# Mixture of experts by sorted slots: three batches gathered by expert, the fourth through all experts

### Which function is being tuned?

```python
h = x @ W_in + b_in
t = h.reshape(B * S, -1)
probs = softmax(t @ W_gate + b_gate)
topv, topi = top_k(probs, 2)
topv = topv / sum(topv)
route = zeros_like(probs).at[arange(tokens)[:, None], topi].set(topv)   # two of 8 are not zero
mid = relu(einsum('nd,edh->neh', t, W1) + b1)        # 8 experts, 128 -> 512
eout = einsum('neh,ehd->ned', mid, W2) + b2          # 512 -> 128
moe_out = einsum('ne,ned->nd', route, eout)
out = moe_out @ W_out + b_out
```

### What was edited?

For batches 0 to 2 the tokens are sorted by expert. The route step keeps, beside the weights, which expert each token picked first and second (`picks`); prefix sums over tokens, made with small matmuls, give each of the 2048 token-and-pick pairs a slot in a list in which each expert's slots are padded to whole blocks of 256. There are 15 such blocks per batch. Token rows are scattered into the list in DRAM by 16 indirect DMAs of GpSimd, each block is loaded and transposed, its expert's weights come by two indirect DMAs (row numbers are computed on the chip), and its result goes through the output weights, back to DRAM, and is gathered by 16 more indirect DMAs per batch; VectorE adds it to the residual with its share. Batch 3 goes through all 8 experts in two halves of 512 as before. There are 45 sorted blocks and 16 dense ones, each of 4 ups and 4 downs. By the new table the sorted ups lie in cycles 100 to 159, 164 to 223 and 228 to 267 (in the last stretch three ups in two cycles), and the 64 dense ups in cycles 268 to 331. Attention stays in cycles 0 to 255.

```diff
+SORTED = 3
+SLOT = 256
+SBLOCKS = 2 * N // SLOT + E - 1
+NS = SORTED * SBLOCKS
+BLOCKS = NS + (HALVES - FIRST_DENSE) * E
+UPS = BLOCKS * CH
+SORT = dict(count=17, rank=19, slots=20, scatter=24, up=36)
+X1S = 5
+GBUFS = 6
+def batch_start(b):
+    return (b + 1) * 2 * NG * PER
+UP_AT = []
+for b in range(SORTED):
+    pace = 2 if b < SORTED - 1 else 3
+    UP_AT += [batch_start(b) + SORT["up"] + 2 * i // pace for i in range(SBLOCKS * CH)]
+UP_AT += [UP_AT[-1] + 1 + i for i in range(UPS - len(UP_AT))]
+DOWN_AT = [c + DOWN_AFTER for c in UP_AT]
+def w1_cycle(n):
+    if first_of_batch(n) or not is_sorted(n):
+        return UP_AT[CH * n] - 4
+    return UP_AT[CH * n - 3]
+def w2_cycle(n):
+    if n % SBLOCKS < 2 or not is_sorted(n):
+        return UP_AT[CH * n] - 2
+    return UP_AT[CH * n - 5] + 5
...
 def split_by_vector(f):
-    return FIRST_UP + f >= CYCLES
+    return UP_AT[f] >= CYCLES
...
 # TensorE
             def up(f):
-                in_parts(b_bank(("up", f)), w_hi[:, n % 2, w], w_lo[:, n % 2, w], t_hi[:, h % 2, :], t_lo[:, h % 2, :],
+                in_parts(b_bank(("up", f))[:, 0:width(n)], w1[:, n % 2, at:at + P], w1[:, n % 2, DM + at:DM + at + P], x_hi, x_lo,
                          True, True).then_inc(sig("b_filled"), 1)
+            def slots_turn(n):
+                pe.wait_ge(sig(f"xs_loaded{n % 2}"), 16 * (n // 2 + 1))
+                fill_b(("xturn", n))
+                for t in range(2):
+                    m = nc.tensor.transpose(b_bank(("xturn", n))[:, P * t:P * (t + 1)], xs[:, n % 2, t, :], ident[:, :])
+                m.then_inc(sig("b_filled"), 1)
+            def rows(n):
+                for t in range(2):
+                    m = mm(b_bank(("rows", n))[:, P * t:P * (t + 1)], eT[:, n % 2, P * t:P * (t + 1)], wout_g[:, n // SBLOCKS, :], start=True, stop=True)
...
 # ScalarE, at the last down of a sorted block
+                            act_fn(eT[:, n % 2, :], bank(D_BANK)[:, 0:SLOT], ACT.Identity, bias=w2[:, n % 2, 2 * DM + CH:2 * DM + CH + 1].bitcast(F32)).then_inc(sig("e_moved"), 1)
...
 # GpSimd
+            def fetch_w(n, part):
+                ...
+                nc.gpsimd.indirect_dma_start(dst[:, n % 2, :].bitcast(F32), None, src[:, :],
+                                             bass.IndirectOffsetOnAxis(wrow[:, b % 2, j:j + 1], 0)).then_inc(sig(f"w{part + 1}_fetched{n % 2}"), 16)
+            def split_slots(n):
+                pool.wait_ge(sig("b_drained"), B_AT["xturn", n] + 1)
+                ...
+                ch.link(copy(xs_hi[:, n % 2, :], xraw[:, :]))
+                tt(xs_lo[:, n % 2, :], xraw[:, :], xs_hi[:, n % 2, :].bitcast(F32), ALU.subtract).then_inc(sig("xs_split"), 1)
+            def scatter(c):      # three columns in each of six cycles
+                b, cols = scatter_step(c)
+                for col in cols:
+                    ...
+                    nc.gpsimd.indirect_dma_start(xs_dram[b % 2][:, :], bass.IndirectOffsetOnAxis(slots[:, b % 2, col:col + 1], 0),
+                                                 trow[:, col % NT, :], None).then_inc(sig("scattered"), 16)
+            def fetch_rows(c):   # two gathers in each of eight cycles
+                b, t = combine_step(c)
+                for k in range(2):
+                    ...
+                    nc.gpsimd.indirect_dma_start(got[:, i % GBUFS, :], None, es_dram[b % 2][:, :],
+                                                 bass.IndirectOffsetOnAxis(slots[:, b % 2, NT * k + t:NT * k + t + 1], 0)).then_inc(sig(f"got{i % GBUFS}"), 16)
...
             for c in range(-LEAD, LAST):
                 if c >= -4 and (c + 4) % PER == 0 and (c + 4) // PER < UNITS:
                     split_max((c + 4) // PER)
...
+                scatter(c)
+                fetch_rows(c)
+                for n in range(NS):
+                    if c == w1_cycle(n):
+                        fetch_w(n, 0)
+                    if c == w2_cycle(n):
+                        fetch_w(n, 1)
+                for f in UPS_IN[c]:
+                    split_mid(f)
+                for n in range(NS):
+                    if c == turn_cycle(n):
+                        split_slots(n)
...
 # VectorE
+            def combine(c):
+                ...
+                for k in range(2):
+                    dve.wait_ge(sig(f"got{i % GBUFS}"), 16 * (i // GBUFS + 1))
+                    m = stt(at, got[:, i % GBUFS, :], shares[:, b % 2, NT * k + t:NT * k + t + 1], at, ALU.mult, ALU.add)
```

More of the change, by code:

```diff
@@ L39, with first_block, is_sorted, width @@
 HALVES = B * 2
-FIRST_UP = 2 * PER * 2 + 15
-BLOCKS = HALVES * E
-UPS = BLOCKS * CH
 DOWN_AFTER = 3
 MIDS = 6
-LAST = FIRST_UP + UPS + 10
-R = dict(load=1, invert=3, den=4, proj=5, moments=6, norm=7, turn=9, win=10, logits=11, gate=12, rturn=16, b2=17)
+SORTED = 3
+SLOT = 256
+SBLOCKS = 2 * N // SLOT + E - 1
+SLOTS = SBLOCKS * SLOT
+COLS = 2 * NT
+PADC = NT
+FIRST_DENSE = 2 * SORTED
+NS = SORTED * SBLOCKS
[6 more added lines that the diff above has]
+    return (b + 1) * 2 * NG * PER
+def first_block(b):
+    return b * SBLOCKS
+def is_sorted(n):
+    return n < NS
+def width(n):
+    return SLOT if is_sorted(n) else HALF
+UP_AT = []
[4 more added lines that the diff above has]
+DOWN_AT = [c + DOWN_AFTER for c in UP_AT]
+UPS_IN, DOWNS_IN = defaultdict(list), defaultdict(list)
+for f in range(UPS):
+    UPS_IN[UP_AT[f]].append(f)
+    DOWNS_IN[DOWN_AT[f]].append(f)
+LAST = DOWN_AT[-1] + 10
+def first_of_batch(n):
+    return is_sorted(n) and n % SBLOCKS == 0
+def w1_cycle(n):
[6 more added lines that the diff above has]
+    return UP_AT[CH * n - 5] + 5
+def turn_cycle(n):
+    return UP_AT[CH * n] - 4
+def row_cycle(n):
+    return DOWN_AT[CH * n + CH - 1] + 1
+def combine_start(b):
+    return row_cycle(first_block(b + 1) - 1) + 3
+def dense_end(h):
+    return DOWN_AT[CH * (NS + (h - FIRST_DENSE + 1) * E) - 1]
+R = dict(load=1, invert=3, den=4, proj=5, moments=6, norm=7, turn=9, win=10, logits=11, gate=12, trow=12, rturn=16, b2=17)
 def half_start(h):
@@ L74 @@
 for h in range(HALVES):
-    for name in ("den", "proj", "turn", "win", "logits", "rturn", "b2"):
+    names = ("den", "proj", "turn", "win", "logits")
+    names += ("trow",) if h < FIRST_DENSE else ("rturn", "b2")
+    for name in names:
         EXTRA[half_start(h) + R[name]].append(("p_" + name, h))
-    EXTRA[FIRST_UP + DOWN_AFTER + (h + 1) * E * CH + 1].append(("fin", h))
+    if h >= FIRST_DENSE:
+        EXTRA[dense_end(h) + 1].append(("fin", h))
+for b in range(SORTED):
+    EXTRA[batch_start(b) + SORT["rank"]].append(("p_rank", b))
+for n in range(NS):
+    EXTRA[turn_cycle(n)].append(("xturn", n))
+    EXTRA[row_cycle(n)].append(("rows", n))
 def split_by_vector(f):
-    return FIRST_UP + f >= CYCLES
-A_KINDS = ("kpsi", "kphi2", "kout", "p_den", "p_proj", "p_logits", "fin")
+    return UP_AT[f] >= CYCLES
+A_KINDS = ("kpsi", "kphi2", "kout", "p_den", "p_proj", "p_logits", "p_rank", "fin")
 def unit_of_max(c):
@@ L95, in order @@
     scores = unit_of_max(c) is not None or 0 <= c < CYCLES
[L96 to L100, removed]
+    values = [("pv", c - 1)] if 0 <= c - 1 < CYCLES else []
+    first = [("up", f) for f in UPS_IN[c][:1]] + [("down", f) for f in DOWNS_IN[c][:1]]
+    second = [("up", f) for f in UPS_IN[c][1:]] + [("down", f) for f in DOWNS_IN[c][1:]]
     now = [("quad", c, 0)] if scores else []
-    now += experts if experts and scores else values
+    now += first if first and scores else values
     if scores:
         now.append(("quad", c, 1))
-    now += EXTRA[c]
-    now += values if experts and scores else experts
+    if not scores:
+        return now + EXTRA[c] + first + second
+    now += second + EXTRA[c]
+    now += values if first else []
     return now
@@ L300, in split_cycle, with first_stage_over, token_half, scatter_step @@
             return 1 + 5 * e
+        SORT_CONSTS = 2 + 3 + CH + 2 * E - 1 + SBLOCKS + 1
+        def first_stage_over(eng):
+            for r in range(2):
+                eng.wait_ge(sig(f"qk_stored{r}"), 48 * B)
+                eng.wait_ge(sig(f"w_stored{r}"), 16 * E)
+            eng.wait_ge(sig("b_drained"), B_AT["v", B - 1, 1] + 1)
+        def token_half(t):
+            return slice(P * t, P * (t + 1))
+        def scatter_step(c):
+            for b in range(SORTED):
+                i = c - batch_start(b) - SORT["scatter"]
+                if 0 <= 3 * i < COLS:
+                    return b, range(3 * i, min(3 * i + 3, COLS))
+            return None, ()
+        def combine_step(c, delay=0):
+            for b in range(SORTED):
+                i = c - combine_start(b) - delay
+                if 0 <= i < NT:
+                    return b, i
+            return None, None
         block = ctx.enter_context(nc.Block())
@@ L335, in max_rows, with load_route @@
                                  mrows[16 * part:16 * part + 16, w % 2, :]).then_inc(sig(f"max_rows{w % 2}"), 16)
-            def load_route(n):
-                h = n // E
```

(109 more changed lines are left out.)

306 lines of the change are left out of this document (241 added, 65 removed).

### Where does the old version spend its time?

One profiled execution on the slowest core, in us unless ns is written; L12 is line 12 of the kernel. 1 busy time (PEld: TensorE's weight loads), 2 busy tenths in 40 slices (PEclk: granted clock), 3 DMA queues, 4 the chain that ended last, 5 costly groups with the idle time before them and its releaser, 6 DMA issues.

```text
span 1151.1 us, 19207 instructions
## 1 busy us (share of the span) xinstructions
PE 1046.4 (91%) x6248; PEld 500.5 (43%) x6248; DVE 864.2 (75%) x1611; ACT 778.9 (68%) x1438; POOL 647.0 (56%) x817
## 2 busy tenths in 40 slices
PE   4567788889999999999999999999999999999797
PEld 3222222324454444444444445444544454445565
DVE  6866778777787777877778778877887778704797
ACT  2057768667876777778777787778777877785342
POOL 3814376235766566656656666667665666663221
PEclk9568879779999999999999999999999999999899
DMA  4515656505444444344442434243444442334363
GB/s 121 157 42 181 206 167 216 189 33 137 116 132 113 141 122 131 106 119 127 130 125 88 142 107 133 88 141 123 132 122 125 129 124 83 106 116 133 116 209 112
DMA packets 91257, 147.91 MB, mean 129 GB/s; under 512 B 14372, under 2 KB 32600, under 8 KB 91160
## 3 DMA queue, kind: packets, MB, share of 16 engines
q1 hardware_dynamic: 91160, 146.70, 42.1%
HBM read 114.54 MB, written 31.59 MB: 127 GB/s over the span
## 4 chain that ended last, share of the span: by engine, by line
PE 75%; DVE 14%; ACT 5%; issue 4%; DMA 1%; POOL 1%; SPq 0%; DVEq 0%; POOLq 0%; ACTq 0%
PE ps L504 19%; PE ps L489 18%; PE ps L468 12%; PE ps L470 9%; PE ps L469 9%; DVE mxp L814 6%; ACT probs L697 4%; DVE mid_lo L975 3%; DVE weighted L966 1%; PE ps L494 1%; PE ps L592 1%; DVE mid_hi L974 1%; PE ps L632 1%; PE ps L611 1%; PE ps L627 1%
## 5 line engine op out<-in xcount | busy, mean ns | idle before, releaser
L814 DVE TENSOR_REDUCE mxp<-ps 128x1 f32<-128x512 f32 x1024 | 655.8, 684 | 184.5 <-PE ps L489 173.8
L697 ACT ACTIVATE probs<-ps 128x512 f32<-128x512 f32 x1024 | 556.1, 595 | 243.7 <-PE ps L494 242.1
L489 PE MATMUL ps<-K,Q 24*128 24x512 f32 x1024 | 270.7, 523 | 75.2 <-DVE mxp L814 36.8
L504 PE MATMUL ps<-probs,V 128*32 128x512 f32 x2048 | 283.3, 626 | 0.2 <-ACT probs L697 0.2
L1100 POOL TENSOR_TENSOR mid_lo<-mid,mid_hi 128x512 fp32r<-128x512 f32 x209 | 267.6, 1280 | 16.7
L489 PEld LDWEIGHTS ps<-K,Q 24*128 24x128 f32 x1024 | 102.6, 191 | 393.6 <-DVE mxp L814 332.1
L494 PE MATMUL ps<-Q,K 32*128 32x512 f32 x1024 | 264.6, 510 | 0.0
L1099 POOL CAST mid_hi<-mid 128x512 fp32r<-128x512 f32 x209 | 128.1, 613 | 213.9 <-ACT mid L697 213.8
L697 ACT ACTIVATE mid<-ps,b1T 128x512 f32<-128x512 f32 x256 | 177.1, 692 | 48.7 <-PE ps L470 25.7
L468 PE MATMUL ps<-t_hi,w_hi 128*128 128x512 f32 x256 | 125.2, 489 | 0.0
L1108 POOL TENSOR_TENSOR accT<-accT,weighted 128x512 f32<-128x512 f32 x64 | 83.7, 1308 | 71.7 <-DVE weighted L966 71.7
(11 more groups left out here) (183 smaller groups left out, 803.2 us busy)
## 6 DMA issues: line engine op xcount, KB each, us to landing
w_hi<-w_dram SPq DMA_DIRECT2D x128, 256.0 KB, 3.0
w_lo<-w_dram SPq DMA_DIRECT2D x128, 256.0 KB, 4.1
route_bc<-route_dram SPq DMA_DIRECT2D x64, 256.0 KB, 4.1
K<-k_dram SPq DMA_DIRECT2D x128, 96.0 KB
o_dram<-oT SPq DMA_DIRECT2D x32, 256.0 KB, 2.0
Q<-q_dram SPq DMA_DIRECT2D x128, 48.0 KB
w_raw<-in_L_ffn_W SPq DMA_DIRECT2D x16, 256.0 KB, 4.4
w_dram<-w_hi SPq DMA_DIRECT2D x8, 512.0 KB, 2.7
```

The source lines that it names most:

```text
L489: mm(a_bank(("max", c, k, i)), Q[wm % BUFS][s, P * nt:P * (nt + 1)], K[wm % BUFS][s, HALF * mh:HALF * (mh + 1)], start=True, stop=True).th ...
L504: m = mm(ps[STRIP * j:STRIP * (j + 1), O_BANK, :], V[:, w // (2 * NG), at:at + STRIP], probs[:, c % 2, j, :], start=(mt == 0), stop=(mt == ...
L697: return act_fn(dst, b_bank(key)[part, cols] if src is None else src(b_bank(key)), func, **kw).then_inc(sig("b_drained"), 1)
L814: red(mxp[:, wm % 2, i // 2, i % 2, 2 * k + j:2 * k + j + 1], a_bank(("max", c, k, j)), X, ALU.max).then_inc(sig("a_drained"), 1)
```

### How fast was the old version?

| what | before |
|---|---|
| time, median of 3 runs | 1163.07 us (1162.29 to 1164.03) |
| profiled execution, own time | 1153.03 us |
| its span | 1151.1 us |
| TensorE busy | 1046.4 us (91%) |
| VectorE busy | 864.2 us (75%) |
| ScalarE busy | 778.9 us (68%) |
| GpSimd busy | 647.0 us (56%) |
| chain that ended last | TensorE 75%, VectorE 14%, ScalarE 5% |
| read from and written to HBM | 114.54 MB, 31.59 MB |

### Faster or slower?

Slower: a run takes 15.1% more time than it did.

The changed kernel takes 1338.22 us (median of 4 runs, 1328.53 to 1342.24) against 1162.68 us. The ratio is 1.151, with an interval of 1.143 to 1.159: 175.5 us slower, where 1126 us was forecast.

A forecast was written before the change was run, and what follows sets the result against it. The prediction took TensorE to bound cycles beside experts, with VectorE's busy time a floor close by. It summed 1163 - 77 - 16 + 46 + 10 = 1126 us, between 1080 and 1175 us.

The forecast's parts named there:

- Step 1: In the 148 attention cycles still beside experts, less TensorE work cuts each from 3.77 to 3.25 us: 77 us saved.
- Step 2: The 61 attention cycles that lose their experts take 3.5 us each despite a lower clock: 16 us saved.
- Step 3: GpSimd's indirect DMAs, queued with the splits and the next group's maxima, add 10 us, a figure no profile row prices.
- Step 4: After attention, ups end at cycle 331, not 302; 29 more dense cycles of 1.6 us, set by VectorE's splits, add 46 us.
- The way to the other side: Sorted cycles stay 3.77 us, those without experts 3.85; tail and stalls add up to about 1219 us; chance of slower 0.19.

### Why was the prediction wrong?

**The main cause of the result.** The change takes expert matmuls out of cycles in which they hid a wait of nearly their own length, so almost nothing is saved; it pays for that with work for GpSimd and a lower clock, and leaves a longer tail. With two thirds of the sorted blocks' matmuls taken away as well, the kernel took 1377.1 us, not less than 1338.2: 16 plain sorted cycles took 57 us both ways. So no saving was there to pay for the rest. Of the loss of 175.5 us, 35 us came back when useless matmuls in the cycles without experts kept the clock up (1303.0 us), 56 us when all indirect DMAs of GpSimd were replaced by plain ones of SyncE between fixed rows (1282.0 us), and 85 us with both. The 56 us are in part clock again, as it rose from 0.93 to 0.99 in the cycles 104 to 223. With both, 87 us are left (1252.8 against 1166.0 us of the kernel before in the same runs). That rest lies by the trace in the tail (167.7 against 107.6 us) and in the crowded cycles 224 to 254 before it (149.9 against 118.3).

**Step 1, cycles beside experts shrink from 3.77 to 3.25 us, 77 us saved: failed.** The prediction priced an up and down with 256 columns at 0.9 us, which was near (six matmuls take 0.8 us, 0.12 us apart at full clock after a first of 0.22). It then took the freed 0.73 us off the cycle, since TensorE had been busy in all of it, and named VectorE's busy time as the only floor. But a wait stood hidden behind the expert matmuls: the second half of the scores needs a PSUM bank that the second exponential of the first half has to leave. In the kernel before, TensorE came to the second half 0.33 us after that exponential had ended, in plain sorted cycles 0.14 us after it, and stood idle 0.44 us first. So the plain cycle fell only from 3.47 to 3.29 us, and it was 3.28 us with two thirds of the remaining expert matmuls left out. With the new transposes and output rows in two of four cycles, 16 plain sorted cycles took 57.3 us, 3.58 on average; eight plain dense ones took 28.2 us, 3.53 on average. With clock and indirect DMAs both mended, the 120 cycles from 104 on took 459.3 us against 461.2.

**Step 2, 61 cycles without experts take 3.5 us, 16 us saved: failed, with the wrong sign.** The prediction had read 3.85 us in the kernel before, in a stretch whose clock changed between 0.90 and 0.67, and still took less, because half of the cycles carry no route work. Over a long run of cycles with nothing beside attention the clock stayed at its lower level (1.2 GHz; 0.50 in cycles 48 to 63), and there TensorE needs 0.73 + 0.76 + 1.86 us plus one wait of 0.8 us, 4.2 us. Where the clock stood at 2.4 GHz such cycles took 2.8 to 3.2 us (four of them from 721 to 733 us, clock 0.99, right behind sorted ones). The stage of 56 cycles rose from 212.7 to 236.9 us, and with 1.49 us of unused matmuls in each of 52 cycles it fell to 202.7. The Trainium skill, "TensorE: Matmul & The Clock Gate", Part 1, puts it that "the default state is throttled, and activity releases the throttle"; by that, work added to a thin stage may shorten it, and this run agrees: 35 us faster.

**Step 3, GpSimd's indirect DMAs cost 10 us: the term was there, and more than five times too small.** Each holds GpSimd 0.98 us and 0.3 us pass to the next, so by my estimate 186 of them take 240 us of one queue. That alone would fit. They come in clusters of three or two a cycle, though, ahead of the split of the middle values and of the maxima of the next group, and the stretch of eight cycles with scatters took 39.2 us against 28.2 without them. All of them off GpSimd were worth 56 us, the weight gathers alone 21. The Trainium skill, "DMA: Bandwidth & Descriptors", section "SWDGE vs HWDGE vs iDMA", says that for a DMA of GpSimd a core of it "runs C++ to compute the descriptor bytes". The trace agrees that GpSimd itself is taken, for 0.98 us by a gather of 516 KB and for 0.98 us by a scatter of 64 KB, 128 rows both; it does not show what is done in that time.

**Step 4, the tail grows by 46 us: right in its rate, short in its length.** Dense ups ran at 6.36 us for four, 1.6 us each, as forecast. The growth was 76.5 us. The 18 sorted ups left over and the route step of the last half shared 12 cycles, which with the last cycle of attention took 42 us (1142 to 1185 us), where the forecast's 1.6 us for each of the 12 made 19. In and right after them stood waits for weights of up to 6.85 us, and the gathers of batch 2's results then held up GpSimd, which adds the dense results.

**A stage that the sum lacked.** The cycles 228 to 254, with three ups in two cycles, were priced at 3.25 us like all sorted ones. The stage from 224 took 5.1 us per cycle, 40 us more than before. With one up per cycle it took 124.9 us in place of 158.3, and the kernel 1319.2 us. At three ups in two cycles the weights stay late even when SyncE fetches them (15.5 us of waits in the whole kernel against 22.1), and with one up per cycle the waits are 2.7 us: by the kernel's table the request for a block's down weights stands 1.3 cycles ahead of their use at the first pace and 3 at the second.

**The way to the other side** was named: cycles with experts stay as long, cycles without them as well, scatters and gathers hold up the scores. It came in all its parts, and was priced at 1219 us, since it had cycles without experts at 3.85 us, not 4.2, stalls at 10 us, and the crowded stage not at all. 19% was too low a chance for it. Busy shares could not warn of it: TensorE was busy 197 of 200 us. The warning stood in the timeline of the kernel before, where the second exponential ended only 0.33 us ahead of the scores that need its bank.

**What stays open.** Whether one more PSUM bank for the exponentials, or another order of values and ups, shortens the sorted cycles was not tried, so that the bank holds them is read from the trace and the code, and is not shown by a run that changes it. How much of the 56 us is GpSimd's queue and how much the clock was not separated. Nor was the rest of 87 us tested piece by piece beyond the pace of batch 2. The cycles 0 to 47, the same work in all kernels, varied from 180.6 to 192.8 us between the traces, which limits what differences under 12 us say.

### What carries over to other kernels?

Before work is taken out of a busy engine, look for what it stands beside: if another engine's step of nearly that length runs in the same gap and the next work needs its result or its buffer, only the difference can be won (here 0.2 of 0.73 us), whatever the busy share says. Where two engines end within 0.1 us of each other, find a cycle in which they end in the other order before you name one of them. A stage with less matmul work can be slower than one with more (4.2 against 3.36 us a cycle here), so check the granted clock in the thinnest stage that exists already and use its time, unreduced. Price every indirect DMA at its time on the issuing queue, per cycle and not on average, and count what stands behind it there.

### What did the runs show of the hardware?

- Less work on TensorE made the kernel slower (1377.1 against 1338.2 us) and more made it faster (1303.0). At a granted clock of 0.50 the same pair of scores took 0.73 us in place of 0.43, and the values 1.86 in place of 1.00.
- An indirect DMA of 128 rows held GpSimd for 0.98 us on average whether it moved 516 KB (4128 bytes a row, 90 of them) or 64 KB (512 bytes a row, 48 scatters).
- At full clock 128x128 weights with 256 columns followed each other at 0.12 us, although one weight load lasts 0.19 us in the records: there the loads overlap each other.
